# Scattering messages and node values into dst order instead of gathering them

### What is the reference?

```python
F_s = householder(reflection(xs, xd)); F_d = householder(reflection(xd, xs))
L_sd = -jnp.einsum('eki,ekj->eij', F_s, F_d)
msg_s = coef[:, None] * jnp.einsum('eij,ej->ei', L_sd, xd)
msg_d = coef[:, None] * jnp.einsum('eji,ej->ei', L_sd, xs)
out = x - zeros.at[src].add(msg_s) - zeros.at[dst].add(msg_d)
x = layernorm(x + relu(out))
# twice:
msg = (h @ W)[row] * norm[:, None]
h = tanh(segment_sum(msg, col) + b)
x = layernorm(x + h)
```

### What does the change do?

GpSimd scatters each step of messages with an indirect DMA to its place in dst order when it has been made, and likewise the node values, into the same table `msg_rows`. The three sum stages load their rows in order, with one plain DMA of the sync engine for each group. The table is cleared at the start; the list of places (`dst_idx`) is now indexed by src order. In the message stage one loop of GpSimd holds the gathers of group g and then the scatters of group g - 7; the counts that `msg_out` and `val_out` wait for are doubled. In the sum stages two register loads of VectorE stand behind the first comparison and no longer ahead of it.

```diff
-            sp.dma_start(msg_rows[ZERO:ZERO + P, :], zero_b[:, 0:CH * RW]).then_inc(none_cleared, 16)
-            sp.dma_start(val_rows[ZERO:ZERO + P, :], zero_b[:, 0:CH * 3 * D]).then_inc(none_cleared, 16)
...
-            def store_msgs(i, q):
-                sp.wait_ge(msgs_ready, i * 4 + (q + 1))
-                sp.wait_ge(pieces_copied, i * 4 + (q + 1))
-                sp.dma_start(msg_v[:, bass.ds(i * 8 + 2 * q, 2), :],
-                             msg_out[q % 2][:, 0, :, :].rearrange("p (s t) c -> p s (t c)", s=2)).then_inc(msg_stored[q % 2], 16)
...
+            def load_rows(l, i, q, warm=True):
+                if warm:
+                    sp.wait_ge(pacc2_ready[l], i * 8 + (2 * q - 6))
+                sp.dma_start(got[q][:, :, :], msg_v[:, bass.ds(i * 8 + 2 * q, 2), :]).then_inc(got_rows[q], 16)
...
-            for g in range(G):
-                if g >= 4:
-                    pool.wait_ge(xs_used, g - 3)
-                for h in range(2):
-                    gather(xs_buf[g % 4][:, h, :, :].rearrange("p t c -> p (t c)"), xd_rows,
-                           src_idx[:, 2 * g + h:2 * g + h + 1]).then_inc(xd_got[g % 4], 16)
...
+            LAG = 7
+            pool.wait_ge(none_cleared, 16 * (NST // 4))
+            for g in range(G + LAG):
+                if g < G:
+                    if g >= 4:
+                        pool.wait_ge(xs_used, g - 3)
+                    for h in range(2):
+                        gather(xs_buf[g % 4][:, h, :, :].rearrange("p t c -> p (t c)"), xd_rows,
+                               src_idx[:, 2 * g + h:2 * g + h + 1]).then_inc(xd_got[g % 4], 16)
+                if g >= LAG:
+                    j = g - LAG
+                    pool.wait_ge(msgs_ready, j + 1)
+                    pool.wait_ge(pieces_copied, j + 1)
+                    for h in range(2):
+                        scatter(dst_idx[:, 2 * j + h:2 * j + h + 1],
+                                msg_out[j % 2][:, 0, h * CH:(h + 1) * CH, :].rearrange("p t c -> p (t c)")).then_inc(msg_stored[j % 2], 16)
+
+            for l in range(2):
+                for k in range(4):
+                    pool.wait_ge(got_rows[k], 16 * (G // 4) * (l + 1))
                 for g in range(G):
-                    if g >= 4:
-                        pool.wait_ge(pacc2_ready[l], 2 * (g - 4) + 2)
-                        if l == 0:
-                            pool.wait_ge(key_copied, g - 3)
                     for h in range(2):
-                        gather(got[g % 4][:, h, 0:CH * width], table,
-                               dst_idx[:, 2 * g + h:2 * g + h + 1]).then_inc(got_rows[g % 4], 16)
...
+                        pool.wait_ge(val_copied[l], 2 * g + h + 1)
+                        scatter(dst_idx[:, 2 * g + h:2 * g + h + 1],
+                                val_out[g % 2][:, h, :, :].rearrange("p t c -> p (t c)")).then_inc(val_stored[l][g % 2], 16)
...
+            for c in range(0, NST * CH * RW, span):
+                act.dma_start(rows_flat[:, c:c + span], zero_b[:, 0:span]).then_inc(none_cleared, 16)
...
                     if later(i, q, 3):
-                        dve.wait_ge(msg_stored[p], i * 32 + 16 * ((q - 1) // 2))
+                        dve.wait_ge(msg_stored[p], i * 64 + 32 * ((q - 1) // 2))
                     v.tensor_tensor(msg_out[p][:, :, :, 2 * D:3 * D].rearrange("p s t c -> p t s c"), low[p][:, :, :, :],
                                     top_half(low[p]), ALU.subtract).then_inc(msgs_ready, 1)
...
-                    if warm > 0:
-                        at = [acc_at(i, q - 1, h, 2) for h in range(2)]
                     for k in range(3):
                         t = slice(cuts[k], cuts[k + 1])
                         last = lanes(lane_hot2[s][:, t, :], rel[:, t, :], t.stop - t.start)
+                        if k == 0 and warm > 0:
+                            at = [acc_at(i, q - 1, h, 2) for h in range(2)]
```

More of the change, by code:

```diff
@@ L93, in gnn_kernel @@
         src_byte = dram("src_byte", [LW, CH * P], U8)
-        msg_rows = dram("msg_rows", [ZERO + P, CH * RW], BF16)
-        val_rows = dram("val_rows", [ZERO + P, CH * 3 * D], BF16)
+        msg_rows = dram("msg_rows", [ZERO, CH * RW], BF16)
         ident = sb("ident", [P, P])
@@ L206, in gnn_kernel @@
         put_src = sb("put_src", [P, NW], I32, of=pb)
-        put_dst = sb("put_dst", [P, NW], I32, of=pb)
         val_src = sb("val_src", [P, NW], of=pb)
@@ L286, in gnn_kernel @@
         wide_tab2 = [sb(f"wide_tabb{k}", [P, 2, 6 * D], BF16, of=pf) for k in range(2)]
-        val_out = [sb(f"val_out{k}", [P, 2, CH, 3 * D], BF16, of=pf) for k in range(2)]
+        val_out = [sb(f"val_out{k}", [P, 2, CH, RW], BF16, of=pf) for k in range(2)]
         node_h = sb("node_h", [P, NBP, D], of=pf)
@@ L408, in gnn_kernel @@
         xd_v = xd_rows.rearrange(flat).rearrange("(s e c) -> e s c", e=P, c=COLS * XW)
-        msg_v = msg_rows[0:ZERO, :].rearrange("(s p) c -> p s c", p=P)
-        val_v = val_rows[0:ZERO, :].rearrange("(s p) c -> p s c", p=P)
+        msg_v = msg_rows.rearrange("(s p) c -> p s c", p=P)
         turn_v = src_wide_v.rearrange("(t k p) -> k t p", k=P, p=P)
@@ L438, in _ @@
                 sp.dma_start(to.rearrange("(p c) o -> p (c o)", p=P), list_keep[:, 0, :]).then_inc(lists_cleared, 16)
-            zero_b = list_keep[:, :, :].rearrange("p l c -> p (l c)").bitcast(BF16)
-            sp.dma_start(msg_rows[ZERO:ZERO + P, :], zero_b[:, 0:CH * RW]).then_inc(none_cleared, 16)
-            sp.dma_start(val_rows[ZERO:ZERO + P, :], zero_b[:, 0:CH * 3 * D]).then_inc(none_cleared, 16)
             sp.wait_ge(sorted_ready, 1)
@@ L491, in _ @@
                 load_src(sw_in[q], sw_got[q], q + 4)
-            store_msgs(0, 0)
             with sp.Fori(1, LAST) as i:
@@ L496, in _, with load_all @@
                     load_src(sw_in[q], sw_got[q], i * 4 + (q + 4))
-                    store_msgs(i, q - 3)
-            for q in range(-3, 4):
-                store_msgs(LAST, q)
-            for l in range(2):
[L502 to L505, removed]
-                if l == 0:
-                    sp.wait_ge(p3_done, 1)
+            def load_rows(l, i, q, warm=True):
+                if warm:
+                    sp.wait_ge(pacc2_ready[l], i * 8 + (2 * q - 6))
+                sp.dma_start(got[q][:, :, :], msg_v[:, bass.ds(i * 8 + 2 * q, 2), :]).then_inc(got_rows[q], 16)
+            def load_all(l):
+                for q in range(4):
+                    load_rows(l, 0, q, warm=False)
+                with sp.Fori(1, G // 4) as i:
+                    for q in range(4):
+                        load_rows(l, i, q)
+            sp.wait_ge(p3_done, 1)
+            for k in range(2):
+                sp.wait_ge(msg_stored[k], 32 * (G // 2))
+            load_all(0)
+            for l in range(2):
                 for q in range(4):
@@ L514, in _ @@
                         load_src(sw_in2[q], sw2_got[l][q], i * 4 + (q + 4), src_byte_v)
-                        store_vals(i, q)
-                for q in range(4):
-                    store_vals(LAST, q)
+                for k in range(2):
+                    sp.wait_ge(val_stored[l][k], 32 * (G // 2))
+                load_all(l + 1)
             sp.wait_ge(out_ready, 1)
@@ L581, in _ @@
                 mark(src_list, put_src[:, b:b + 1], val_src[:, b:b + 1])
-                mark(dst_list, put_dst[:, b:b + 1], val_dst[:, b:b + 1])
+                mark(dst_list, put_src[:, b:b + 1], val_dst[:, b:b + 1])
             mark(dst_list, put_pad[:, :], val_pad[:, :])
@@ L594, in _, with scatter @@
             pool.wait_ge(wide_stored, 32)
-            for g in range(G):
-                if g >= 4:
-                    pool.wait_ge(xs_used, g - 3)
-                for h in range(2):
-                    gather(xs_buf[g % 4][:, h, :, :].rearrange("p t c -> p (t c)"), xd_rows,
-                           src_idx[:, 2 * g + h:2 * g + h + 1]).then_inc(xd_got[g % 4], 16)
-            def gather_rows(l, table, width):
+            def scatter(index, rows):
+                return pool.indirect_dma_start(out=msg_rows, out_offset=bass.IndirectOffsetOnAxis(index, 0), in_=rows, in_offset=None,
+                                               bounds_check=ZERO - 1, oob_is_err=False)
@@ L663, in _ @@
             root(2)
+            act.wait_ge(list_zeroed, 1)
+            rows_flat = msg_rows.rearrange("(p n) c -> p (n c)", p=P)
+            zero_b = list_keep[:, :, :].rearrange("p l c -> p (l c)").bitcast(BF16)
+            span = 4 * CH * RW
+            for c in range(0, NST * CH * RW, span):
+                act.dma_start(rows_flat[:, c:c + span], zero_b[:, 0:span]).then_inc(none_cleared, 16)
             act.wait_ge(at_ready, 1)
@@ L745, in copy_pieces @@
                     act.wait_ge(pacc_ready, i * 4 + (q - 1))
-                    act.wait_ge(msg_stored[s], i * 32 + 16 * (q // 2))
+                    act.wait_ge(msg_stored[s], i * 64 + 32 * (q // 2))
                 else:
@@ L816, in copy_keys @@
```

(30 more changed lines are left out.)

### What did one profiled run look like?

The page is one execution under the profiler, slowest core; times in us unless marked ns, Lnnn a source line. Parts: engine busy times, 40 slices in busy tenths (PEclk is TensorE's granted clock), DMA queues, the critical chain, the costliest instruction groups (busy, mean ns, idle before and its releaser), DMA issues.

```text
span 9038.5 us, 312908 instructions
## 1 busy us (share of the span) xinstructions
PE 5758.0 (64%) x116055; PEld 5014.4 (55%) x116055; DVE 7206.8 (80%) x11568; ACT 5328.0 (59%) x12211; POOL 3598.4 (40%) x2803
## 2 busy tenths in 40 slices
PE   7970001889789989999989974444554444554443
PEld 6750001888767777777777764444554444554443
DVE  6768992444479999999999987778997778998777
ACT  5640000222277777777777778885557775556776
POOL 4501004777523333333333336661005773004775
PEclk9999999999877777777777765555555555555555
DMA  3000001999733333333333322235663224664224
GB/s 44 13 7 9 0 18 61 331 334 333 285 109 95 96 96 97 95 95 98 94 96 97 95 75 65 65 64 104 180 180 96 65 65 84 182 179 115 65 64 54
DMA packets 524396, 971.25 MB, mean 107 GB/s; under 512 B 134852, under 2 KB 349060, under 8 KB 507156
## 3 DMA queue, kind: packets, MB, share of 16 engines
q1 hardware_dynamic: 376532, 717.71, 24.8%
q0 software_dynamic: 127872, 252.39, 12.4%
q10 hardware_dynamic: 19904, 0.13, 0.2%
HBM read 684.63 MB, written 285.30 MB: 107 GB/s over the span
## 4 chain that ended last, share of the span: by engine, by line
PE 37%; DVE 16%; issue 12%; DMA 10%; POOL 9%; ACT 8%; ACTq 4%; DVEq 3%; SPq 1%; POOLq 0%
POOL got L555 8%; PE ps L977 7%; PE ps L1022 6%; PE ps L1009 6%; PE ps L1048 4%; PE ps L890 4%; DMA val_rows<-val_out 4%; DMA dw_in<-dst_wide 4%; PE ps L992 4%; PE ps L947 3%; DVE lane_hotb L1512 2%; DVE keys L1291 2%; DVE keys L1290 2%; ACTq L845 2%; DVE wide_hotb L1717 2%
## 5 line engine op out<-in xcount | busy, mean ns | idle before, releaser
L1512 DVE TENSOR_TENSOR lane_hotb<-rel_all,iota_b 128x1024 bf16<-128x1024 bf16 (+1 forms) x2196 | 1606.6, 732 | 552.7 <-issue 411.0
L1048 PE MATMUL ps<-got,lane_hotb 128*128 128x48 bf16 x23424 | 1067.5, 215 | 1231.9 <-DVE lane_hotb L1512 1146.1
L555 POOL DMA_INDIRECT got<-val_rows,dst_idx x976 | 1146.8, 1175 | 1691.5 <-DMA val_rows<-val_out 1351.0
L1048 PEld LDWEIGHTS ps<-got,lane_hotb 128*128 128x128 bf16 x23424 | 973.8, 117 | 1325.7 <-DVE acc L1521 1232.2
L555 POOL DMA_INDIRECT xs_buf<-xd_rows,src_idx x488 | 869.7, 1782 | 2028.2 <-DVE mirr L1610 1882.5
L1717 DVE TENSOR_SCALAR wide_hotb<-sw_inb,slot_id 128x2048 bf16<-128x2048 uint8 x976 | 1187.2, 1282 | 53.9 <-DMA sw_inb<-src_byte 48.2
L1082 PE MATMUL ps<-wide_tabb,wide_hotb 128*128 128x48 bf16 x15616 | 712.0, 215 | 549.4 <-DVE wide_hotb L1717 337.0
L671 ACT ACTIVATE row_tab<-parts 128x192 bf16 x128 | 46.4, 363 | 1613.3 <-DVE xd_out L1458 910.0
L1082 PEld LDWEIGHTS ps<-wide_tabb,wide_hotb 128*128 128x128 bf16 x15616 | 649.5, 118 | 612.1 <-issue 405.1
L808 ACT ACTIVATE apartb<-iota_b,rel_negb 128x256 bf16<-128x256 bf16 x2196 | 956.0, 498 | 33.2
L1022 PEld LDWEIGHTS ps<-w2c,hid 128*128 128x128 f32 x7808 | 957.3, 200 | 7.8
(11 more groups left out here) (357 smaller groups left out, 11003.4 us busy)
## 6 DMA issues: line engine op xcount, KB each, us to landing
dw_in<-dst_wide SPq DMA_DIRECT2D x128, 1312.0 KB
xd_rows<-xd_out SPq DMA_DIRECT2D x128, 984.0 KB
sw_in<-src_wide SPq DMA_DIRECT2D x244, 512.0 KB, 3.8
sw_inb<-src_byte SPq DMA_DIRECT2D x488, 256.0 KB, 3.9
val_rows<-val_out SPq DMA_DIRECT2D x488, 192.0 KB, 2.5
msg_rows<-msg_out SPq DMA_DIRECT2D x244, 200.0 KB, 2.1
got<-val_rows,dst_idx POOLq DMA_INDIRECT x976
src_key<-chunk_keys,src_idx POOLq DMA_INDIRECT x488
```

The lines of the kernel that those rows point to most:

```text
L555: return pool.indirect_dma_start(out=into, out_offset=None, in_=table, in_offset=bass.IndirectOffsetOnAxis(index, 0))
L1048: last = mm(ps_sum[q % 2 * 2 + h][:, half * 3 * D:(half + 1) * 3 * D], lane_hot2[s][:, h * CH + t, half * P:(half + 1) * P], got[q % 4][:, ...
L1512: return v.tensor_tensor(to.rearrange("p t (j k) -> p t j k", k=2), rel.unsqueeze(2).to_broadcast(shape), iota_b[:, :].rearrange("p (j k) ...
```

### How long did it take before?

| what | us |
|---|---|
| time, median of 3 runs | 9045.34 (9041.76 to 9054.92) |
| profiled execution: its own time / its span | 9040.25 / 9038.5 |
| busy in the span: VectorE, TensorE, ScalarE, GpSimd | 7206.8, 5758.0, 5328.0, 3598.4 |
| in 6800 to 7300 (a sum stage): VectorE, ScalarE, GpSimd busy of 500 | 388.37, 377.59, 370.55 |
| in 6300 to 6800 (an expand stage): VectorE, ScalarE, GpSimd busy of 500 | 477.33, 276.64, 0.00 |
| one `wide_hotb` comparison of VectorE (two in each group of an expand stage) | 1.282 |
| one `lane_hotb` comparison (three in each group of a sum stage) | 0.732 |
| one add of sums into `acc` in a sum stage (two in each group) | 0.248 |
| messages: median from issue to landing of a store of `msg_rows` | 2.1 |

### Did it help?

Change in run time: +21.3%.

The kernel after takes 10,969.4 us (median of 8 runs, 10,957.5 to 10,979.9) against 9,043.6 us before (8 runs): a ratio of 1.2128, with a 95% interval of 1.2115 to 1.2141. It is slower by 1,926 us. The profiled execution took 10,966.4 us, its span is 10,964.6 us.

The account below looks back on a forecast made before the run. VectorE's turn (11.44 us) was taken to pace the message stage, GpSimd's gathers the sum stages. 9045 + 1450 (messages) - 180 (sums) + 195 (expands) = 10,510 us, range 9,950 to 11,050.

Parts of the forecast that it names:

- The message stage: Message write waits for scatters queued behind gathers that wait for the same turn's `mirr`: 6.0 us later over 241 turns, +1450 us.
- some waits that vanish: In each message turn, some VectorE waits on ScalarE disappear, so about 6.6 us of delay was counted as 6.0.
- The sum stages: GpSimd's gathers set 3.03 us a group; without them VectorE needs 2.7; 0.25 us off each of 732 groups, -180 us.
- The expand stages: Two scatters (2 x 1.27 us) against two comparisons of 1.282 us, plus 0.4 us for each of 488 groups: +195 us.
- the turnaround: In the expand stages, landing times on two copies of `val_out` add 0.4 us to each of 488 groups.
- The strongest way to the other side: Message write does not wait, expand stages keep VectorE's pace, only the sum stages count: 8860 us; faster was given 0.11.

### Why was the prediction right, and where it was mis-sized?

The forecast was 10,510 us, slower at 0.87, with a range of 9,950 to 11,050; the measured time is 10,969 us. The direction and the main cause were right, and one term of the sum was three times too small. The main cause is the message stage: VectorE's last message write waits in every turn for GpSimd's scatters, which adds 1,467 of the 1,926 us lost; the expand stages add the other 641, and the sum stages give 181 back.

**The message stage, forecast +1,450 us, measured +1,467.** The step was: the last message write of a turn waits for scatters that stand in GpSimd's order behind gathers which wait for `mirr` of the same turn, and `msg_out` has only two copies, so the whole way through GpSimd (7.75 us by the rows of before) enters VectorE's turn, less the 1.11 us that lay there anyway and some waits that vanish: 6.0 us. The mechanism held. The turn went from 11.70 to 17.73 us, the way from `mirr` to the write is 7.36 us, and VectorE's idle time before the write is 1,462.6 us in all. That the size came out to the tenth is partly luck, as two misses cancel. The way was reckoned 0.39 us too long: the two gathers were taken at 2.36 and 1.15 us, as they ran beside a working VectorE, and took 1.79 and 0.97 now that it stands still, while the second scatter took 2.40 us to the write in place of 2.1. And 0.64 us was taken off for waits that vanish, without a row for it, where 0.22 vanished. The cause itself was shown, not only read: with the scatters one place earlier (a lag of 6 groups in place of 7, nothing else changed) the kernel took 9,506.9 us, 1,462 less, and the idle time before the write was 0.0. With the lag of 7 kept and four copies of `msg_out` it took 9,505.0. The scatters' own work costs nothing once the chain is open, as GpSimd does as many of them in all three; in the closed chain it is part of the 7.36 us.

**The sum stages, forecast -180 us, measured -181.** The step was: GpSimd's gathers set the pace at 3.03 us a group, VectorE alone would need 2.7, and 0.25 us comes off each group. The size is right, the account only in part. The three stages gained 77.9 + 50.4 + 52.7 us, from about 3.1 to about 2.9 us a group. The 3.03 was read in the second sum stage; in the first, which gained most, GpSimd waited 164 us for TensorE. After, VectorE does not reach 2.7, as it waits 0.52 us a group for TensorE's sums. And VectorE's 411 us of idle time ahead of its comparisons, at the place of the two register loads that moved, are gone as well; the forecast put that at nothing. How much of the gain comes from the loads and how much from the gathers was not tried apart, so the agreement to 1 us is luck.

**The expand stages, forecast +195 us, measured +641.** Here the sizing failed. I took a scatter's time, 0.97 us, from the marks that GpSimd writes during the sort, and set two of them with their gaps, 2.54 us, against VectorE's two comparisons, 2.56 us, as if the two engines ran side by side without touching. In the expand stage a scatter took 1.54 us in the mean: 0.97 with VectorE idle, 1.97 when it lay within VectorE's comparisons, with 585 of the 587 long ones ending a fixed 0.06 to 0.13 or 0.84 to 0.85 us after a comparison had ended. The rows of before had a sign of it: beside a working VectorE the first gather of a pair took 2.36 us in the message stage. GpSimd was then busy or between two scatters for 555 of 600 us (lag 6, 6300 to 6900 us) and all but set the pace, 3.9 us a group. The second part, the turnaround, I had put at 0.4 us a group, without rows to work it out from: ScalarE may copy into one of two buffers only when the scatters of two groups before have landed. With the comparisons cut to 16 of their 2048 columns (most node values are then missing; a scatter takes 0.97 us) and two copies it held a group to about 3.2 us, 0.6 above the 2.54 us of four copies.

The two causes hide each other. With lag 6 the kernel takes 9,507 us; four copies of `val_out` alone save 53 us, because GpSimd is busy nearly all the time anyway; comparisons cut to 16 columns alone save 334, and no more, because then the two copies bind; both together save 641, and the kernel takes 8,866 us. One thing stays open: the short comparisons take away VectorE's own work too, not only its effect on GpSimd. VectorE's full comparisons ran at 624 us a stage before the change, so their length alone does not make 945; but a kernel with full comparisons on another engine, or of a kind that leaves GpSimd alone, was not tried.

The Trainium skill has a sentence for the contention. "SBUF — State Buffer", section "Who interferes with whom", states that VectorE and GpSimd share one pair of ports to SBUF, that a `tensor_scalar` in a two-port mode takes it for the whole instruction, and that GpSimd, which generates the descriptors of its own DMAs, is then starved; "DMA: Bandwidth & Descriptors", section "SWDGE vs HWDGE vs iDMA", adds that DMAs issued by the sync or scalar engine are immune. The trace agrees as far as it goes: the comparisons are `tensor_scalar`, scatters within them take twice as long and end just after one of them has ended, and before the change, with the sync engine's stores in the same place, a stage took 624 us. Whether these comparisons ran in a two-port mode, no run here shows.

The strongest way to the other side that was named (the write does not wait, the expand stages keep VectorE's pace, and the sum stages' gain alone counts, 8,860 us) is almost what the kernel with lag 6, four copies and short comparisons took, 8,866 us. Its two conditions were the right ones to name, and the change met neither. But that kernel does not show that they can be met with all the work done: its expand stages kept the old pace with VectorE's comparisons cut short.

### What carries over to other kernels?

When a store moves to an in-order engine, follow what stands ahead of it in that engine's order: if that waits for the consumer's present turn, and the consumer waits for the store, all of it enters the turn, and one place in the order or one more pair of buffers opens it again. Take the time of an instruction from a stretch where the same neighbours are busy, not from a quiet one. Where a buffer wait and a slow engine stand together, undoing either alone shows too little; try both at once before calling one small.

### What did the runs show of the hardware?

GpSimd's indirect scatters of 128 rows of 800 bytes take 0.97 us when VectorE is idle and 1.97 us in the mean when they lie within VectorE's comparisons of 128x2048 bf16 from uint8. Of 587 longer than 1.1 us 463 ended 0.06 to 0.13 us after the end of a comparison and 122 ended 0.84 or 0.85 us after one; beside comparisons of 16 columns they took 0.97 us again. The gathers of the message stage show something alike in the kernel with lag 6: 2.40 us for the first of a pair while VectorE computes beside it, 1.15 in the median for the second. In the change, where VectorE soon stands still, they took 1.79 and 0.97. The gathers of the second sum stage of before took 1.20 us beside shorter `tensor_tensor` comparisons. What decides between these was not tried apart.
